# Perceiver block on one core: where the next batch's rows are turned within the stage of the score maxima

### What does this kernel compute?

```python
x = x + xattn(ctx_1024, layernorm(x), mask)     # the stage of this study
x = x + local_attn(layernorm(x))
x = x + expert_ffn(layernorm(x))

def xattn(x, latents, mask):
    xn, ln_lat = layer_norm(x), layer_norm(latents)
    q = ln_lat @ Wq
    k, v = split(concat([xn, ln_lat], axis=1) @ Wkv)
    weight = einsum("bhld,bhnd->bhln", q * scale, k * scale)
    weight = where(mask of rows, latents always kept, -max)
    out = softmax(weight) @ v      # a shift per query and head is needed: the row maximum
    return out @ Wout
```

### What does the change do?

The rows of a batch are turned between its two latent halves instead of after both, and the turned shifts of the batch before last follow the second half. ScalarE copies in the new order.

```diff
@@ maxima(b, first, last), TensorE @@
                 latent_step(0)
+                if not first:
+                    turn_pairs(b)
                 latent_step(1)
-                if not first:
-                    if b >= 2:
-                        turn_shifts(b - 2)
-                    turn_pairs(b)
+                if b >= 2:
+                    turn_shifts(b - 2)
                 with pe.Fori(0, n) as i:
                     pair(i)
                 if last:
@@ ScalarE @@
             turned_pairs(1)
             for b in range(1, B - 1):
+                turned_pairs(b + 1)
                 shifts(b - 1)
-                turned_pairs(b + 1)
             shifts(B - 2)
```

### What did one profiled run look like?

The page is one execution under the profiler, slowest core; times in us unless marked ns, Lnnn a source line. Parts: engine busy times, 40 slices in busy tenths (PEclk is TensorE's granted clock), DMA queues, the critical chain, the costliest instruction groups (busy, mean ns, idle before and its releaser), DMA issues.

```text
span 298.5 us, 7182 instructions
## 1 busy us (share of the span) xinstructions
PE 252.6 (85%) x2271; PEld 136.2 (46%) x2271; DVE 220.6 (74%) x373; ACT 134.4 (45%) x216; POOL 125.8 (42%) x200
## 2 busy tenths in 40 slices
PE   3999679687686989999999999999979786489994
PEld 2645222543343433555553554446346564343553
DVE  5689689789989796766666573755766888559984
ACT  1467668400202026556455545544545367225541
POOL 3737877816960015344254435444540300103641
PEclk9999989877989799999999999999999999559999
DMA  6500110061000001000000000000000000000000
GB/s 171 183 3 0 35 37 0 1 229 64 2 2 2 1 2 38 12 4 0 2 0 0 0 0 0 2 0 0 2 1 3 2 4 2 0 2 0 0 3 35
DMA packets 5706, 6.33 MB, mean 21 GB/s; under 512 B 1584, under 2 KB 4784, under 8 KB 5552
## 3 DMA queue, kind: packets, MB, share of 16 engines
q1 hardware_dynamic: 5536, 5.98, 6.4%
q10 hardware_dynamic: 144, 0.00, 0.0%
HBM read 5.65 MB, written 0.26 MB: 20 GB/s over the span
## 4 chain that ended last, share of the span: by engine, by line
PE 40%; DVE 26%; issue 14%; POOL 10%; ACT 5%; DMA 2%; DVEq 1%; POOLq 1%; SPq 1%; ACTq 0%
DVE reg L1389 5%; PE ps L614 4%; DVE qq L1296 4%; POOL reg L421 4%; PE ps L617 4%; PE ps L670 3%; DVE reg L1418 3%; PE ps L712 3%; PE ps L532 3%; PE ps L534 3%; PE ps L533 3%; PE ps L714 3%; PE ps L713 3%; DVE reg L1424 2%; POOL rs L370 2%
## 5 line engine op out<-in xcount | busy, mean ns | idle before, releaser
L421 POOL CAST reg<-reg 128x512 f16<-128x512 f32 x64 | 48.8, 767 | 80.1 <-PE ps L714 49.9
L1418 DVE TENSOR_TENSOR reg<-reg 128x512 f16<-128x512 f32 x64 | 44.7, 711 | 33.4 <-POOL reg L421 33.4
L1046 ACT ACTIVATE reg<-ps,reg 128x512 f32<-128x512 f32 x48 | 31.5, 686 | 23.4 <-DVE reg L1418 17.8
L994 ACT ACTIVATE qq<-ps 128x1024 f16<-128x1024 f32 (+7 forms) x54 | 31.1, 597 | 20.8 <-PE ps L557 5.5
L994 ACT ACTIVATE reg<-ps 128x1024 f16<-128x1024 f32 (+2 forms) x24 | 18.1, 754 | 44.6 <-PE ps L583 33.0
L1389 DVE TENSOR_REDUCE reg<-ps 128x1024 f32 x24 | 28.7, 1221 | 6.0 <-PE ps L617 5.4
L614 PE MATMUL ps<-zcT,qq 128*128 x96 | 22.1, 319 | 7.0 <-DVE reg L1389 3.0
L1051 ACT ACTIVATE reg<-ps 128x1024 f16<-128x1024 f32 x16 | 16.4, 1023 | 17.6 <-PE ps L670 15.0
L1424 DVE SCALAR_TENSOR_TENSOR reg<-ps,reg 128x1024 f16<-128x1024 f32 x16 | 19.5, 1220 | 6.1 <-ACT reg L1051 6.1
L617 PE MATMUL ps<-mkb,identb 128*128 128x512 bf16 x48 | 21.8, 455 | 0.0
L712 PE MATMUL ps<-reg,zc 128*128 128x512 f16 x48 | 18.3, 381 | 2.5 <-DVE reg L1418 2.4
(11 more groups left out here) (241 smaller groups left out, 552.3 us busy)
## 6 DMA issues: line engine op xcount, KB each, us to landing
reg<-in_L_ffn_w SPq DMA_DIRECT2D x1, 2112.0 KB, 7.7
raw<-in_ctx SPq DMA_DIRECT2D x6, 128.0 KB, 2.2
reg<-in_L_xattn_Wkv SPq DMA_DIRECT2D x2, 256.0 KB, 4.7
reg<-in_L_xattn_Wq SPq DMA_DIRECT2D x1, 512.0 KB, 6.0
reg<-in_L_xattn_Wkv SPq DMA_DIRECT2D x1, 512.0 KB, 6.9
wo_s<-in_L_xattn_Wout SPq DMA_DIRECT2D x1, 512.0 KB, 8.1
xs<-in_x SPq DMA_DIRECT2D x1, 256.0 KB, 5.0
qq<-reg SPq DMA_DIRECT2D x16, 4.0 KB, 1.8
```

The lines of the kernel that those rows point to most:

```text
L421: pool.tensor_copy(ph[:, k, :], p32[:, k, :]).then_inc(s["p_hi"], 1)
L994: return act.activation(o, i, ACT.Copy)
L1046: act.activation(p32[:, k, :], ps[:, k, :], ACT.Exp, bias=bias, scale=XSCALE).then_inc(s["exp_done"], 1)
L1418: dve.tensor_tensor(pl[:, k, :], p32[:, k, :], ph[:, k, :], ALU.subtract).then_inc(s["p_ready"], 1)
```

### How fast was the old version?

| what | value |
|---|---|
| time, median of 3 runs (lowest to highest) | 300.89 us (299.75 to 301.26) |
| the profiled execution: its own time | 300.49 us |
| its span in the profile | 298.5 us |
| TensorE, busy share of the span | 85% |
| VectorE | 74% |
| ScalarE | 45% |
| GpSimd | 42% |
| mean granted clock of TensorE | 0.943 |
| stage of the maxima, from the page's chain and timeline | about 57.6 to 110.6 us |

### Did it help?

The edit cost 0.63% of the run time.

| | before | after |
|---|---|---|
| median of 22 runs (lowest to highest) | 301.10 us (299.75 to 306.18) | 303.61 us (300.41 to 305.49) |
| ratio, with its 95% interval | | 1.0063 (1.0042 to 1.0085) |
| the profiled execution: its own time, its span | 300.49, 298.5 us | 303.83, 302.1 us |

The ratio is taken from undisturbed runs alone, so it is nearer to 1 than the ratio of the two medians. The kernel became slower, by 0.6%: about 1.9 us of 301. The prediction had been 299.6 us.

The account below looks back on a forecast made before the run. The prediction took the stage as a chain passing between VectorE, which reduces blocks in 1.2 us each, and TensorE. Gains of 0 + 0.6 + 0.7 = 1.3 us gave 299.6 us, range 298.5 to 301.3.

Parts of the forecast that it names:

- Batch 2, forecast a gain of 0.6 us: Batch 2: first scores 1 us earlier, VectorE's shifts end 0.7 us later, first reduction near 82.7 instead of 83.13; 0.6 us gained.
- TensorE's half of it: Batch 2 on TensorE: second latent half starts near 79.0 instead of 77.67, first scores near 80.1, 1 us earlier.
- Batch 1, forecast 0: Batch 1: VectorE's four reductions run without a gap, so an earlier TensorE is worth nothing; 0 us.
- Batch 3, forecast a gain of 0.7 us: Batch 3, built like batch 2: TensorE carries the chain until the reduction at 101.28; gain 0.5 to 1.1 us, say 0.7.
- Nothing behind takes it back: Behind the stage: VectorE's last shifts lead straight into the attention, so the 1.3 us gain is kept.
- The way to the other side, 302.3 us: TensorE's slow phase falls elsewhere; only VectorE's later second half counts, 0.7 us in two batches; slower by over 0.5%: chance 0.10.

### Why was the prediction wrong?

The main cause: in the new order VectorE comes to the arithmetic on the shifts of batch 2 so late that its rounding runs into two instructions of GpSimd on end, the last subtraction for the expert weights and a memset. It takes 2.97 us instead of 0.51, and TensorE, which stands still for 3.82 us in that time, comes back at half its clock (granted 0.51). Batch 2 takes 18.35 us instead of 15.64. With the memset and the copies behind it moved to an idle time of GpSimd, and the new order kept to the instruction, batch 2 took 15.12 us and the kernel 300.47 us (ratio to before 0.9986, 0.9950 to 1.0021), against 303.61 us (1.0063, 1.0042 to 1.0085) with the new order alone. The same move in the old order changed nothing (1.0004, 0.9963 to 1.0045). With the memset moved TensorE was also at its full clock behind the shifts (granted 1.00). So the memset and what follows from it are shown as the cause; how the loss divides between the blocked rounding and the lower clock is read from the traces, not tested.

The shift in phase is larger than the change in batch 2 alone. Before, the arithmetic started 1.64 us ahead of GpSimd's last subtraction (80.09 against 81.73); after, 0.02 us ahead of it (82.19 against 82.21). Of these 1.62 us, 0.68 come from the later second half in batch 2, 0.60 from what batch 1 lost, and 0.34 from a stage that started later against GpSimd's work, which the change does not explain. By the rows of the old trace, 0.68 us alone would have started the subtraction at 80.77, still within the GpSimd instruction that ended at 80.94, and would have cost about nothing (an estimate).

**Batch 2, forecast a gain of 0.6 us; it lost 2.7.** This is the step that failed. It was put thus: VectorE "ends its shifts 0.7 us later, near 82.6, and starts the first reduction there". (Its own terms, 0.43 us for the earlier first reduction and 0.27 us for the wait ahead of the next, make 0.7 rather than 0.6.) TensorE's half of it was right: the second half came later (VectorE waited 0.58 us for it), the first scores followed at once, and the wait of 1.21 us for them was gone. But the forecast had the operations on the shifts take as long as before and only end 0.7 us later: their durations were carried over from the old trace as if they were costs. They were in large part waits. The same subtraction of 32 elements took 1.33, 0.90, 0.18 and 0.50 us in the four batches of the kernel before, and the first two end within 0.1 us of an instruction of GpSimd. An operation whose duration changes by a factor of seven at one size is probably blocked by something, and moving it changes the price. The sum of batch 2 in the two traces: the three operations on the shifts take 3.58 us (0.18 + 2.97 + 0.43) instead of 1.60 (0.90 + 0.51 + 0.19), which is +1.98; VectorE's waits for TensorE come to 2.43 us (0.58 + 0.96 + 0.48 + 0.41) instead of 1.48 (1.21 + 0.27), which is +0.95; small gaps take back 0.22. Together +2.71.

**Batch 1, forecast 0; it lost 0.6 us.** The argument was that its reductions had no gap, so that an earlier TensorE is worth nothing. That holds for a gain but not for a loss. Before, TensorE spent its phase at the lower clock on the first groups, while VectorE was busy with the shifts. In the new order it does these early at the full clock, waits for VectorE (2.17 us), and meets the lower clock in the third and fourth, for which VectorE waits 0.47 and 0.48 us. The two profiled executions with the new order in batch 1 took 10.32 and 11.14 us for it, the six with the old one 9.26 to 9.88. Where GpSimd held the subtraction alike (1.54 and 1.49 us, with the memset moved in both), batch 1 took 11.14 us in the new order and 9.88 in the old one. With the old order in batch 1 alone (and the memset moved) it took 9.32 us. The kernel had nothing of it: it took 301.28 us (ratio 1.0023, 0.9999 to 1.0046), and in its trace batch 2 took 16.72 us, 1.08 us more than before: the operations on the shifts took 0.49 us more and the waits for TensorE 0.68 us more.

**Batch 3, forecast a gain of 0.7 us; it gained 0.64.** Right in sign; that the size agrees so well is in part luck. GpSimd is idle there. In four profiled executions each, the old order took 15.68, 14.83, 14.88 and 15.97 us for batch 3, and the new one 15.04, 14.48, 14.41 and 14.35. With the new order in batch 3 alone that batch took 14.41 us instead of 15.68, and the kernel 300.23 us (ratio 0.9976, 0.9943 to 1.0010), so that at the level of the whole kernel the gain is not proven.

**Nothing behind takes it back.** Right, though here it was a loss that was passed on: from the final maximum to the end it is 189.7 us before and 189.8 after.

**The way to the other side, 302.3 us.** It named the later second half and the shifted phase of the lower clock. The second was real in batch 1 and behind the block in batch 2, but the larger term, VectorE blocked by GpSimd, was not in it. The ratio makes 1.9 us of loss, and the range ended at 301.3.

**What stays open.** It is open whether the lateness of VectorE costs something by itself. The old order with VectorE merely made 1.5 us late in batch 2, where it had as much idle and blocked time, took 304.89 us (ratio 1.0130, 1.0048 to 1.0212, from three executions only). Its one profiled execution had GpSimd late by chance, no collision and no loss (300.41 us). With GpSimd's memset moved as well, the late kernel took 302.49 us (1.0031, 0.9990 to 1.0073), and its trace shows the loss in batch 3 and behind the stage, at a mean granted clock of 0.930 instead of 0.943. The two intervals overlap, so the memset's share in the cost of lateness is not shown, and TensorE's clock may carry some of it; that was not isolated. Nor is it known how many executions of the new kernel hold the collision: one was profiled, GpSimd's start varies, and 2 of the 22 took only 300.41 us. Nor was it tried why the rounding did not get in between GpSimd's subtraction and its memset, while with the old order in batch 1 the same rounding did get in between GpSimd's subtraction and its copy (it ended at 82.63, the subtraction at 82.60), as the shifts' subtraction did in the old trace.

### What carries over to other kernels?

Before a small VectorE operation is moved, or made later by a neighbour, compare the durations of all its instances at one size: here 0.18 us against 0.90 or 1.33 meant that it waited for GpSimd, and its price in the new place has to be read from what GpSimd does there. A stretch without idle time of VectorE says only that an earlier TensorE gains nothing; it can still lose, if TensorE's phase at the lower clock then falls on work that somebody waits for. GpSimd's work that nobody waits for belongs where VectorE only reduces from PSUM; in the old order its memset cost nothing in either such place (ratio 1.0004). What counts is the phase of the two engines against each other, and all that comes ahead of the place adds to it, not only the change there.

### What did the runs show of the hardware?

- A VectorE rounding of 128x32 elements took 0.18 us with GpSimd idle, and 2.97 us when it started 0.36 us behind a GpSimd subtraction (1.54 us) with a memset (1.79 us) right behind that: it waited for both. A memset of VectorE 0.2 us before it, in the same GpSimd subtraction, took its usual 0.18 us. For the GpSimd memset, which reads nothing, the Trainium skill (SBUF — State Buffer, "Who interferes with whom") says that a two-port operation of VectorE contends with GpSimd, while one with two inputs does so only with a GpSimd instruction that reads SBUF. The trace agrees in that the rounding, which has one input, waited for the memset to end; whether it ran in a two-port mode no row shows.
- Which operation is hit changes from kernel to kernel: with the new order and an early memset it was the subtraction (1.39 us), with batch 1 put back the rounding (1.22 us) and the last step (0.69 us). GpSimd's start depends on the landing of a DMA, and the first copy began at 69.29 to 71.52 us in the profiled executions, while VectorE's batch 1 began at 67.81 to 68.66 us.
- Behind 3.8 us without work TensorE was granted 0.51 of its clock for 5.1 us of nearly full work, and then 1.00 again. Behind 2.24 us without work, in the same batch with the memset moved, it was granted 1.00; behind 2.33 us, with the old order in batch 1 as well, 0.57 over 4.0 us. So nearly the same idle time went with either level.
